# A decoder kernel: who adds the causal mask of the second attention, TensorE or VectorE

**Trace summary.** One profiled execution on the slowest core, in us unless ns is written; L12 is line 12 of the kernel. 1 busy time (PEld: TensorE's weight loads), 2 busy tenths in 40 slices (PEclk: granted clock), 3 DMA queues, 4 the chain that ended last, 5 costly groups with the idle time before them and its releaser, 6 DMA issues. The chain is left out here.

```text
span 1186.7 us, 16695 instructions
## 1 busy us (share of the span) xinstructions
PE 1071.4 (90%) x5324; PEld 833.2 (70%) x5324; DVE 757.5 (64%) x1703; ACT 545.4 (46%) x1396; POOL 444.4 (37%) x534
## 2 busy tenths in 40 slices
PE   8789999999699996999999996869999999988995
PEld 3568888888555543777777774658877877866784
DVE  2687685844477874799999766746267276273534
ACT  3235555566366664322222333455455555454334
POOL 1455343433200101134454323658177187283000
PEclk9999999999799998999999998979999999999997
DMA  7000000000500001611110001000000002000001
GB/s 245 1 1 1 2 1 1 1 1 2 120 1 1 1 1 39 237 41 40 41 41 1 1 1 72 1 0 2 1 1 1 1 2 107 3 1 1 1 1 36
DMA packets 33678, 31.10 MB, mean 26 GB/s; under 512 B 19604, under 2 KB 30805, under 8 KB 32951
## 3 DMA queue, kind: packets, MB, share of 16 engines
q1 hardware_dynamic: 33592, 30.04, 8.1%
HBM read 28.98 MB, written 1.05 MB: 25 GB/s over the span
## 5 line engine op out<-in xcount | busy, mean ns | idle before, releaser
L700 POOL TENSOR_SCALAR L_prob<-L_prob,L_rinv 128x128 f32<-128x128 f32 (+1 forms) x256 | 109.9, 442 | 189.6 <-DVE L_rinv L601 188.7
L460 ACT ACTIVATE L_prob<-bank,L_nmx 128x128 f32<-128x128 f32 (+1 forms) x256 | 104.8, 419 | 23.2 <-DVE L_nmx L597 23.0
L276 PE MATMUL bank<-w_hi,L_xh 128*128 128x512 f32 x192 | 91.7, 478 | 18.4 <-DVE L_xl L524 12.9
L1071 ACT ACTIVATE M_silu<-bank 128x512 f32<-128x512 f32 x52 | 31.1, 598 | 153.8 <-PE bank L1036 153.8
L499 ACT ACTIVATE L_probT<-bank 128x384 f32<-128x384 f32 x128 | 62.4, 488 | 67.8 <-PE bank L338 65.3
L928 DVE TENSOR_REDUCE X_mx<-bank 128x2 f32<-128x512 f32 x128 | 80.3, 683 | 19.5 <-PE bank L858 19.5
L695 POOL TENSOR_TENSOR L_q_rot<-L_t_cos,L_t_sin 128x512 f32<-128x512 f32 x40 | 51.2, 1279 | 97.8 <-DVEq L573 96.5
L338 PE MATMUL bank<-ident,L_prob 128*128 128x128 f32 x384 | 65.3, 279 | 23.3 <-POOL L_prob L700 23.1
L909 ACT ACTIVATE X_probT<-bank 128x512 f32<-128x512 f32 x128 | 68.2, 606 | 37.3 <-PE bank L867 37.1
L1525 POOL TENSOR_TENSOR M_lo_g<-raw_g,M_hi_g 128x768 fp32r<-128x768 f32 x9 | 16.6, 1844 | 177.7 <-DVE M_hi_d L1365 177.7
L276 PE MATMUL bank<-w_lo,L_xh 128*128 128x512 f32 x192 | 79.7, 415 | 0.0
(11 more groups left out here) (309 smaller groups left out, 2967.3 us busy)
## 6 DMA issues: line engine op xcount, KB each, us to landing
wA<-in_L_attn_w_qkv SPq DMA_DIRECT2D x4, 1280.0 KB, 12.9
raw_g<-in_L_ffn_wg SPq DMA_DIRECT2D x16, 192.0 KB, 3.8
raw_u<-in_L_ffn_wu SPq DMA_DIRECT2D x16, 192.0 KB, 4.2
raw_d<-in_L_ffn_wd SPq DMA_DIRECT2D x8, 384.0 KB, 5.1
ffn_raw<-in_L_ffn_W SPq DMA_DIRECT2D x3, 1024.0 KB, 8.8
wA<-in_L_attn_Wq SPq DMA_DIRECT2D x4, 512.0 KB, 7.7
wA<-in_L_attn_Wo SPq DMA_DIRECT2D x1, 2048.0 KB, 14.5
P_wo<-in_L_attn_w_o SPq DMA_DIRECT2D x1, 2048.0 KB, 8.6
```

Source lines behind the costliest of these rows:

```text
L276: m = pe.matmul(b_proj[u % 2][:, :], x[:, kc, i * P:(i + 1) * P], ww, start=(kc == 0 and z == 0), stop=(kc == KC - 1 and z == 2))
L460: m = act.activation(prob[:, n % 3, c0:c1], b_score[n % 2][:, c0:c1], ACT.Exp, bias=nmx[:, n % 4, i:i + 1], scale=-1.0, accum_out=rsum[:, ...
L700: m = pool.tensor_scalar(prob[:, n % 3, c0:c1], prob[:, n % 3, c0:c1], rinv[:, n % 4, i:i + 1], 1.0, ALU.mult, ALU.mult)
```

**Old kernel.**

| what | value |
|---|---|
| median of 3 runs | 1187.63 us (1185.52 to 1188.15) |
| the profiled execution, its time | 1188.94 us |
| the profiled execution, its span | 1186.7 us |
| mean granted TensorE clock | 0.963 of full speed |
| TensorE (PE) busy | 1071.4 us, 90% |
| VectorE (DVE) busy | 757.5 us, 64% |
| ScalarE (ACT) busy | 545.4 us, 46% |
| GpSimd (POOL) busy | 444.4 us, 37% |
| first attention, 75 to 300 us: PE / DVE busy | 220.22 / 147.93 of 225 us |
| second attention, 850 to 930 us: PE / DVE busy | 75.00 / 45.61 of 80 us |
| second attention, 1040 to 1087 us: PE / DVE busy | 40.29 / 30.09 of 47 us |
| the 64 products with the mask (L328) | first at 771.3, last at 1084.3 us |

**Task.**

```python
def _L1_attn_ref(x, w_qkv, w_o, q_norm_w, q_norm_b, k_norm_w, k_norm_b):
    qkv = x @ w_qkv.T
    qg, k, v = jnp.split(qkv, [2 * H * D, 2 * H * D + KV * D], axis=-1)
    q, gate = jnp.split(qg, 2, axis=-1)
    ...
    scores = jnp.einsum('bhqd,bhkd->bhqk', q, k) / math.sqrt(D)
    causal = jnp.tril(jnp.ones((S, S), bool))
    scores = jnp.where(causal[None, None], scores, -jnp.inf)
    attn = jax.nn.softmax(scores, axis=-1)
    out = jnp.einsum('bhqk,bhkd->bhqd', attn, v)
    out = out.transpose(0, 2, 1, 3).reshape(B, S, H * D)
    out = out * jax.nn.sigmoid(gate)
    return out @ w_o.T
```

**Patch.** In the second attention the third product of `scores` is left out; `maxima` of VectorE adds the mask to the two diagonal blocks in PSUM before it takes the minima, and waits for its own add in between, as it does in the first attention.

```diff
-                    m = pe.matmul(ps[:, P:3 * P], QT[:, par, h, P:T], KT[:, par, j, :], start=False, stop=not gated,
+                    m = pe.matmul(ps[:, P:3 * P], QT[:, par, h, P:T], KT[:, par, j, :], start=False, stop=True,
                                   skip_group_check=True)
-                    if gated:
-                        m = pe.matmul(ps[:, 0:2 * P], identb[:, :], bcast(maskb[:, :], 2), start=False, stop=True,
-                                      skip_group_check=True)
                     m.then_inc(scored, 1)
...
                     dve.wait_ge(scored, n + 1)
                     if n >= 4:
                         dve.wait_ge(exp_done, n - 3)
-                    if not gated:
-                        diagonal = ps[:, 0:2 * P].rearrange("p (i s) -> p i s", i=TPB)
-                        v = vown.up(dve.tensor_tensor(diagonal, diagonal, bcast(maskb[:, :], TPB), ALU.add))
-                        dve.wait_ge(vown.sem, v)
+                    diagonal = ps[:, 0:2 * P].rearrange("p (i s) -> p i s", i=TPB)
+                    v = vown.up(dve.tensor_tensor(diagonal, diagonal, bcast(maskb[:, :], TPB), ALU.add))
+                    dve.wait_ge(vown.sem, v)
                     dve.tensor_reduce(nmx[:, n % 4, 0:1], ps[:, 0:P], AX, ALU.min)
                     dve.tensor_reduce(nmx[:, n % 4, 1:2], ps[:, P:3 * P], AX, ALU.min).then_inc(max_ready, 1)
```

**Forecast.** The prediction took TensorE to bound the second attention: 1187.6 us, less 5 for dropped products, plus 3 for longer waits behind VectorE's adds, rounded down a little to 1185.0 us, with a range of 1180.5 to 1191.0 us.

**Effect.** New time over old: 1.0047, so close to no change.

The kernel became slower: 1192.89 us (median of 6 runs, 1190.67 to 1194.09) against 1187.52 us (6 runs, 1185.52 to 1188.15), a ratio of 1.0047 (95% interval 1.0032 to 1.0061). That is 5.4 us more, where 1185.0 us was forecast, about 2.5 us less than before. The profiled execution took 1192.09 us, its span is 1189.9 us.

What follows compares the result with a forecast made beforehand.

Steps and rivals of the forecast that it cites:

- What bounds the stage: Second attention: TensorE bounds it, busy nine tenths and more in nearly every slice from 771 to 1084 us.
- about 0.1 us: Second attention, per head: the slot of the dropped mask product on TensorE; 64 heads give 6 to 7 us.
- about 5 us should arrive: Some 48 heads of the second attention where TensorE is the limit: there the saved slots shorten the kernel by about 5 us.
- some 3 us: Second attention, where VectorE is behind: about half of TensorE's 16 waits for probabilities grow by 0.4 us, taking back some 3 us.
- where TensorE waits for probabilities, it falls into a wait: Second attention: at TensorE's waits for probabilities, as in the last sequence, the saved slot of about 0.1 us brings no gain.
- The sum: Whole kernel: 1187.6 - 5 + 3, rounded down a little as some waits have causes on GpSimd alone: 1185.0 us.
- its upper end: Second attention: VectorE behind in half the heads, lag adds up, 16 waits each grow 0.5 us, some new ones: 1191 us.
- Its lower end: Whole kernel: 1180.5 us, the fastest time in the predicted range, given without a case of its own.

**Why the prediction was wrong.**

The forecast took 1187.6 us, gave about 5 us for 64 products that leave TensorE, took back some 3 us for adds on VectorE, and came to 1185.0 us. The main cause of the measured slowdown of 5.4 us is TensorE's clock, which the forecast left out. With the product gone, TensorE arrives about 0.25 us earlier at two waits for probabilities, in rounds 18 and 34 of the loop over the heads. These waits (which the profile shows with GpSimd's normalised probabilities at their end) grew from 1.8 to 2.07 us, and behind the longer wait the granted clock often fell from 2.4 to 1.2 GHz. With the change left whole and only these two waits filled with discarded products, the kernel took 1186.57 us in place of 1192.89 us, 6.3 us less, and the clock stayed at its upper level in both rounds. The larger part of that, not shown to be all, is the clock's there: between the two traces 3.3 us lie in the second sequence, behind the fall of round 18, and 2.2 us in the last one, behind a transfer that landed late (below).

- **What bounds the stage: right.** TensorE is busy nine tenths or more in eight of the eleven slices that touch the second attention, and VectorE has room. With product and add together, the first three sequences of the second attention took 247.2 us, and 247.7 us before: 48 adds of 0.43 us, 20.6 us of work, cost nothing there.
- **The time that one product takes out of TensorE's stream, "about 0.1 us": right; "about 5 us should arrive": too much.** From the scores to the second projection product it was 0.78 us and became 0.67 us. But only about 8 rounds of a sequence got shorter by it. With the change and the product kept besides the add in four heads (17, 18, 33, 34), and with the change and its two waits filled, neither trace has a fall in the two rounds, and heads 1 to 48 took 245.2 and 245.4 us against 247.7 us: a gain of 2.3 to 2.5 us.
- **The price of the adds, "some 3 us": nearly right, but in another place.** It was forecast for waits all over the stage, behind LayerNorms and double projection steps. Measured, it lies in the last sequence alone, where no projections fill TensorE: 51.7 us became 53.8 us with product and add together, and 53.6 us with the change and its waits filled. In this sequence the probabilities are on the path, and with product and add TensorE's waits for them grew from 6.6 to 10.1 us.
- **The gain "where TensorE waits for probabilities, it falls into a wait": this step failed.** The forecast took it that a product that is saved ahead of a wait is worth nothing there, at worst. The wait takes the 0.1 us, but a longer wait has a price of its own. In the traces the clock fell behind 5 of the 8 waits of 2.06 to 2.08 us in these two rounds, and behind none of the 8 waits of 1.81 to 1.84 us. The kernel with no mask in the second attention at all (neither product nor add) shows it without any add: 1187.56 us, no faster than before, with a fall in round 34.
- **What a fall costs.** It depends on whether the fall is one more or takes the place of a later one. The kernel before has one fall in the second sequence and one in the third, in rounds 22 and 38. Without a mask the fall of the third came in round 34 in place of 38: 85.9 us against 84.3 us for the second, which kept its fall in round 22. With the change made in heads 17, 18, 33 and 34 alone both moved forward so, and each sequence took 1.5 us more than before. In the change the second sequence has two falls, in rounds 18 and 23, and took 87.6 us; the third has one, in round 38, and took 84.1 us: 3.5 us. A stretch at half clock was about 3.4 us long (windows of 8.2 us at a mean of 0.80 and of 8.3 us at 0.79), so it can take no more than 1.7 us by itself; in rounds 18 and 19 of the change, 0.9 + 0.5 us over the same rounds of the next sequence were lost. The rest is handed on through the LayerNorm rounds, where VectorE's minima end 9.6 us after the scores in round 22 (7.2 us before), TensorE waits in rounds 21 and 23 where it did not, and the clock falls again in round 23. How the rest divides among these was not taken apart.
- **The sum.** Products -2.4 us, adds of the last sequence +1.9 to +2.1 us: without the falls in rounds 18 and 34 the change makes no difference that shows (ratio 0.9992, 0.9980 to 1.0004, with the waits filled). The forecast of -2.5 us was too good by 2 us in its terms and missed a term of 6 us. That the range ended at 1191 us was the same error: its upper end came from growing waits only, and had no clock in it. Its lower end, 1180.5 us, came from no term of the sum.

A part is open. At 5 falls in 8 rounds, and some 3.4 us for each, an execution of the change would lose 2 x 5/8 x 3.4 = 4.2 us, an estimate from few traces; 6.3 us went when the two waits were filled. In the trace of the change, one transfer landed late (2.6 us after its issue, and 1.7 us before), VectorE stood behind it, the clock fell there too, and the last sequence was 2 us longer than in the other kernels with these adds. It was late (2.5 us) in the trace with the products put back for the last sequence as well, which shows that the adds there don't cause it. The traces show what it met: in these two, and in none of the other seven, a packet of the instruction stream (16 KB, 1.0 us) began 0.5 to 0.6 us after the transfer's issue and ran beside it. How often the two meet in the untraced runs isn't known. Since filling the waits also adds instructions and moves times, a part of the 6.3 us may be that the two no longer met.

The Trainium skill, in "TensorE: Matmul & The Clock Gate", section "HAM oscillation — how this bites in real kernels", tells of a kernel whose waits throw TensorE back to its lower clock again and again, so that each stretch of work behind a wait starts cold. By that rule, the traces agree where the clock fell: the output products behind the wait took 1.92 us for 1.03 us. Behind 3 of the 8 equal waits it did not fall. The same page of the Trainium skill, in "What's actually happening", says that the hardware's observation runs free and isn't tied to the kernel's start, so that the point at which the clock changes varies between runs. This case agrees in this: equal waits of 2.06 us had a fall or not, and the kernel with four heads changed ran in two groups, 1184.9 to 1186.5 us and 1188.1 to 1191.4 us.

**What to carry to other kernels.**

A slot saved ahead of a wait isn't harmless: look at the granted clock behind every long wait of TensorE, and ask whether the change makes that wait longer. Where it does, leave work in front of the wait, or fill it: 32 discarded products took the changed kernel from 1192.89 to 1186.57 us here, which is no more than back to where it was before the change. A mixture can be better than either form: with the product in the 21 heads where VectorE is busiest and TensorE soon waits, and the add in the 43 others, the kernel took 1184.78 us (ratio 0.9981). How much of that comes from the adds that went and how much from the waits was not taken apart. And when the times of one kernel lie in two groups (1184.9 to 1186.5 us and 1188.1 to 1191.4 us with four heads changed), think of something that happens only in some executions, and don't read the cause from one trace.

**What the runs showed of the hardware.**

- The fall of TensorE's clock was a matter of a quarter of a microsecond of wait: none in 8 rounds with waits of 1.81 to 1.84 us, 5 in 8 with 2.06 to 2.08 us, the work ahead being the same but for one or two small products. In the LayerNorm rounds 22 and 38 the clock fell at the end of, or right behind, 12 of 13 waits of 2.70 to 3.00 us, and behind none of the 5 that were 1.60 to 1.72 us long.
- An earlier fall can take the place of a later one: with falls in rounds 18 and 34 the waits of rounds 22 and 38 were 1.6 us long in place of 2.75 us, and no fall followed them (the kernel before with the change in heads 17, 18, 33 and 34). The count of falls stayed, and each sequence was 1.5 us longer.
- Discarded bf16 products with 256 columns, 16 of them in 1.91 us, kept the clock up over the same stretch.
- One transfer of a 128x128 matrix landed after 1.6 to 1.8 us in seven traces and after 2.5 and 2.6 us in two; in these two a 16 KB packet of the instruction stream, 1.0 us long, ran beside it.
